# A decoder layer on one core: the last batch's feed-forward in two halves of 256 tokens

## What was changed

Only the last batch's feed-forward is changed, and with it the hand-written orders.

- The router's result (PJ), the entmax chain, AT, the gates, Z1G, ZH, ZL, the inner blocks and Z2 of the last batch come twice, for tokens 0 to 255 and 256 to 511. EN 7 to EN 13 are the parts of the second half's chain, with a semaphore en_step_b of its own; each half has 35 steps (the steps that go tile by tile come two at a time in place of four). H 8 to H 15 and ZM 8 to ZM 15 are the second half's, on 256 columns. The four gelu buffers become eight of half the width.
- POOL gets two power steps per half (half_power) in place of two, and they stand between the LN3 powers in its queue. keep is gone for the last batch: Y adds to res3 itself.
- The last batch is stored in two pieces of 256 KB, each after its own Y.
- All six order lists are written anew. Around the tail's start: Z2 and Y of the batch before come earlier among DVE's steps, OT 3 stands ahead of Z1G and ZL, X2 0 and X2 1 between H 0 and H 1, ZM 0 and ZM 1 among the first S. In the cross-attention: both LN3A of the first half ahead of SU 7, X3 and PJ of the first half ahead of O 3's last parts, EN 0 and EN 1 ahead of O 3, EN 2 and EN 3 ahead of the second LN3A.

The diff, cut to its core (the lists from the place where the halves begin):

```diff
 TAIL_PE
+    (8, "T", 5, 0), (8, "O", 2, 0), (8, "O", 2, 1), (8, "O", 2, 2), (8, "H", 2, 0), (8, "X3", 0, 0), (8, "T", 6, 0),
+    (8, "X3", 1, 0), (8, "O", 2, 3), (8, "O", 3, 0), (8, "T", 7, 0), (8, "O", 3, 1), (8, "PJ", 0, 0), (8, "PJ", 0, 1),
+    (8, "O", 3, 2), (8, "O", 3, 3), (8, "H", 3, 0), (8, "H", 4, 0), (8, "H", 5, 0), (8, "ZM", 2, 0), (8, "ZM", 3, 0),
+    (8, "X3", 2, 0), (8, "X3", 3, 0), (8, "H", 6, 0), (8, "H", 7, 0), (8, "PJ", 1, 0), (8, "ZM", 4, 0),
+    (8, "PJ", 1, 1), (8, "ZM", 5, 0), (8, "ZM", 6, 0), (8, "ZM", 7, 0), (8, "Z1", 0, 0), (9, "Y", 0, 0),
+    (9, "Y", 1, 0), (9, "AT", 0, 0), (9, "G", 0, 0), (9, "G", 1, 0), (8, "Z1", 1, 0), (9, "H", 0, 0), (9, "H", 1, 0),
+    (9, "H", 2, 0), (9, "H", 3, 0), (9, "ZM", 0, 0), (9, "H", 4, 0), (9, "ZM", 1, 0), (9, "AT", 1, 0), (9, "H", 5, 0),
...
+    (9, "ZM", 6, 0), (9, "ZM", 7, 0), (9, "G", 2, 0), (9, "G", 3, 0), (10, "Y", 0, 0), (9, "H", 8, 0), (9, "H", 9, 0),
...
+    (9, "ZM", 14, 0), (9, "ZM", 15, 0), (10, "Y", 1, 0))
 TAIL_DVE
+    (8, "OT", 0), (8, "OT", 1), (8, "EN", 6), (8, "Y", 0), (8, "ON", 0), (8, "ON", 1), (8, "Y", 1), (8, "OT", 2),
+    (8, "WO", 0), (8, "LN2S", 0), (8, "LN2S", 1), (8, "OT", 3), (8, "Z1G", 0), (8, "LN2M", 0), (8, "ZL", 0),
+    (8, "LN2A", 0), (8, "LN2A", 1), (8, "ON", 2), (8, "ON", 3), (8, "X2", 0), (8, "X2", 1), (8, "WO", 1),
...
+    (8, "O", 1), (8, "LN3S", 0), (8, "LN3S", 1), (8, "LN3M", 0), (8, "LN3A", 0), (8, "LN3A", 1), (8, "SU", 7),
+    (8, "O", 2), (8, "X3", 0), (8, "LN3S", 2), (8, "X3", 1), (8, "EN", 0), (9, "EN", 1), (8, "O", 3), (8, "LN3S", 3),
+    (8, "LN3M", 1), (9, "EN", 2), (9, "EN", 3), (8, "LN3A", 2), (8, "LN3A", 3), (8, "X3", 2), (8, "X3", 3),
+    (9, "EN", 4), (9, "EN", 5), (8, "EN", 7), (9, "EN", 8), (9, "EN", 9), (9, "Z2", 0), (9, "EN", 10), (9, "EN", 6),
+    (9, "EN", 11), (9, "Y", 0), (9, "Z1G", 0), (9, "Y", 1), (9, "ZL", 0), (9, "EN", 12), (9, "EN", 13), (10, "Z2", 0),
+    (9, "Z1G", 1), (9, "ZL", 1), (10, "Y", 0), (10, "Z2", 1), (10, "Y", 1))
...
-            for g in (B - 3, B - 2, B - 1):
+            for g in (B - 3, B - 2):
                 store(At(None, g))
-            sp.wait_ge(out_done, 16 * B)
+            for n in range(2):
+                taken(sp, At(None, B + 1), "Y", n)
+                sp.dma_start(out[B - 1:B].rearrange("a (t p) d -> p (a t) d", p=P)[:, 2 * n:2 * n + 2], res3[:, 2 * n:2 * n + 2]
+                             ).then_inc(out_done, 16)
+            sp.wait_ge(out_done, 16 * (B + 1))
...
+        def half_of(g, kind, i, per):
+
+            h = i // per if closing(g, kind) else 0
+            return h, slice(D * h, D * h + D) if closing(g, kind) else slice(0, N)
...
-            def up(g, m):
-
+            def up(g, i):
+                m = i % 8
+                h, tok = half_of(g, "H", i, 8)
                 if m == 0:
-                    pe.wait_ge(zl, g.times(1, 0))
-                y = fill(pe, g, "H", m)
+                    pe.wait_ge(zl, g.times(1, h))
+                y = fill(pe, g, "H", i)[:, 0:tok.stop - tok.start]
...
-            def entmax(g, part):
+            def entmax(g, part, h):
                 V = nc.vector
+                last = is_last(g)
+                steps = en_step_b if h else en_step
+                ts = slice(2 * h, 2 * h + 2) if last else slice(0, TT)
...
+            def half_power(g, h, n):
+
+                steps, base = (en_step_b, 0) if h else (en_step, g.times(EN, 0))
+                gp.wait_ge(steps, base + (EN_VAR, EN_HALF - 5)[n])
+                v = en_vec(h)
+                G.tensor_tensor(v[:, (4, 9)[n], :], v[:, 3, :], half[:, n, 0:2], ALU.pow
+                                ).then_inc((en_rstd, en_sqrt)[n], 1)
...
                 if project:
                     deviation(0, g + 3)
+                if is_last(g):
+                    half_power(g, 0, 0)
                 deviation(2, g, (1,) if is_last(g) else (0,))
+                if is_last(g):
+                    half_power(g, 0, 1)
...
-            entmax_powers(At(None, B - 1))
-            keep(At(None, B - 1))
+            half_power(At(None, B - 1), 1, 0)
+            half_power(At(None, B - 1), 1, 1)
```

More of the change, by code:

```diff
@@ L1120, in z1, with turn_a @@
                                 for k in range(KT)]).then_inc(y_full, 1)
-            def turn_a(g):
-                pe.wait_ge(en_step, g.times(EN, 0))
-                y = fill(pe, g, "AT", 0)
-                for t in range(TT):
-                    last = nc.tensor.transpose(y[0:2 * E, P * t:P * t + P],
+            def turn_a(g, i):
+                h, cols = half_of(g, "AT", i, 1)
+                if closing(g, "AT"):
+                    pe.wait_ge(*((en_step_b, EN_HALF) if h else (en_step, g.times(EN, EN_HALF - EN))))
+                else:
+                    pe.wait_ge(en_step, g.times(EN, 0))
+                y = fill(pe, g, "AT", i)
+                for t in range(TT)[cols.start // P:cols.stop // P]:
+                    last = nc.tensor.transpose(y[0:2 * E, P * t - cols.start:P * t + P - cols.start],
@@ L1152, in result @@
             def result(g, n):
-                pe.wait_ge(z2_taken, g.times(1, -1))
+                pe.wait_ge(z2_taken, g.times(1, -1 + (n if closing(g, "Y") else 0)))
                 y = fill(pe, g, "Y", n)
@@ L1202, in task @@
                     if kind == "PJ":
-                        router(g, part)
+                        router(g, 2 * i + part)
                     if kind == "Z1":
@@ L1622, in x_sums, with step, count @@
                 nc.vector.reciprocal(cst[:, n, 2, :], cst[:, n, 1, :]).then_inc(c_rcp, 1)
-            en_n = [0]
-            def step(ins):
-                en_n[0] += 1
-                ins.then_inc(en_step, 1)
-            def entmax(g, part):
-                V = nc.vector
+            en_n = [0, 0]
+            def entmax(g, part, h):
+                V = nc.vector
+                last = is_last(g)
+                steps = en_step_b if h else en_step
+                ts = slice(2 * h, 2 * h + 2) if last else slice(0, TT)
+                tiles = range(TT)[ts]
+                nt = len(tiles)
+                en_x_, en_s_, en_c_, en_m_, seg_ = ((en_half(ap[:], h) if last else ap[:])
+                                                    for ap in (en_x, en_s, en_c, en_m, seg))
+                v_ = en_vec(h) if last else en_v[:]
+                def step(ins):
+                    ins.then_inc(steps, 1)
+                    en_n[h] += 1
+                def count():
+                    return en_n[h] if h else g.times(EN, en_n[h])
@@ L1634, in after, with row @@
                 def after():
-                    dve.wait_ge(en_step, g.times(EN, en_n[0]))
+                    dve.wait_ge(steps, count())
                 def after_apart():
-                    wait_apart(dve, dve_passed, en_step, g.times(EN, en_n[0]))
+                    wait_apart(dve, dve_passed, steps, count())
                 def flat(ap):
                     return ap.rearrange("p a b -> p (a b)")
+                def row(k):
+                    return en[:, k, ts]
                 if part == 0:
-                    en_n[0] = 0
@@ L1651, in entmax @@
+                    s = row(1)
+                    V.tensor_reduce(s, y, axis=AX, op=ALU.add).then_inc(done(g, "PJ", h), 1)
+                    taken(dve, g, "PJ", h)
+                    step(V.tensor_reduce(v_[:, 0, :], s, axis=AX, op=ALU.add))
                     after()
-                    step(V.scalar_tensor_tensor(out=en[:, 0], in0=ln_bc(en_v[:, 0, :], E), scalar=-1.0 / E, in1=s,
+                    step(V.scalar_tensor_tensor(out=row(0), in0=ln_bc(v_[:, 0, :], E), scalar=-1.0 / E, in1=s,
@@ L1664, in entmax @@
                     after_apart()
-                    for q in range(TT):
-                        step(V.max(en_x[:, 0, q, 0:8], en[:, 3, q, :]))
+                    for n, q in enumerate(tiles):
+                        step(V.max(en_x_[:, 0, n, 0:8], en[:, 3, q, :]))
                     after_apart()
-                    for q in range(TT):
-                        step(V.match_replace(en[:, 1, q, :], en_x[:, 0, q, 0:8], en[:, 3, q, :], -1e30))
+                    for n, q in enumerate(tiles):
+                        step(V.match_replace(en[:, 1, q, :], en_x_[:, 0, n, 0:8], en[:, 3, q, :], -1e30))
@@ L1670, in entmax @@
                     after_apart()
-                    for q in range(TT):
-                        step(V.max(en_x[:, 0, q, 8:16], en[:, 1, q, :]))
+                    for n, q in enumerate(tiles):
+                        step(V.max(en_x_[:, 0, n, 8:16], en[:, 1, q, :]))
                 if part == 2:
-                    dve.wait_ge(en_rstd, g.times(1, 1))
+                    dve.wait_ge(en_rstd, g.times(1, 1 + h))
                     after()
-                    step(V.tensor_tensor(en_s[:, 0], en_x[:, 0], ln_bc(en_v[:, 4, :], E), ALU.mult))
@@ L1721, in entmax @@
-                    step(minus(en_v[:, 5, :], en_v[:, 7, :], en_v[:, 9, :]))
```

(9 more changed lines are left out.)

166 lines of the change are left out of this document (94 added, 72 removed), and 150 rows, old and new, of tables (LAST_ACT, LAST_DVE, LAST_PE, TAIL_ACT).

## The computation

```python
x = x + attention(layernorm(x), 16 heads)            # self-attention, two masked score entries
x = x + cross_attention(layernorm(x), ctx)           # 16 heads of 64, 64 context rows per batch
n = layernorm(x)                                     # the feed-forward, below
a = entmax15(layernorm_noaffine(n @ proj))           # per token over 16 experts
h = gelu(((n,1) @ Win1 * (a @ C1)) @ Wout1.T)        # rank 128 -> 1024 features
y = ((h,1) @ Win2 * (a @ C2)) @ Wout2.T              # 1024 -> rank 128 -> 256
x = x + y
```

## The kernel as it stood

| | us |
|---|---|
| runs before | 1083.95, 1092.02, 1093.68 (median 1092.02) |
| profiled execution | 1085.39 |
| its span, first to last instruction | 1083.6 |
| granted TensorE clock, mean over the span | 0.981 |
| PE busy / DVE / ACT / POOL | 1000.3 / 766.6 / 619.3 / 149.2 |

### One profiled run, no edit

One profiled execution on the slowest core, in us unless ns is written; L12 is line 12 of the kernel. 1 busy time (PEld: TensorE's weight loads), 2 busy tenths in 40 slices (PEclk: granted clock), 3 DMA queues, 4 the chain that ended last, 5 costly groups with the idle time before them and its releaser, 6 DMA issues.

```text
span 1083.6 us, 16347 instructions
## 1 busy us (share of the span) xinstructions
PE 1000.3 (92%) x5310; PEld 573.8 (53%) x5310; DVE 766.6 (71%) x1575; ACT 619.3 (57%) x848; POOL 149.2 (14%) x174
## 2 busy tenths in 40 slices
PE   5889998999989999899999998999889998998997
PEld 4434433546545745465555645474546544555764
DVE  3557554788788768876797669876897688637762
ACT  2345664654546666566647665666666656654532
POOL 2000000022011300121012200230012102111321
PEclk9899998999989999999999999999999999999999
DMA  6588675543230042111511051114211140021001
GB/s 159 149 238 255 187 222 164 170 146 108 55 113 12 21 155 61 50 31 31 183 52 29 12 180 44 35 25 140 75 49 30 30 166 21 1 107 50 1 1 39
DMA packets 91288, 97.41 MB, mean 90 GB/s; under 512 B 10547, under 2 KB 76790, under 8 KB 89174
## 3 DMA queue, kind: packets, MB, share of 16 engines
q1 hardware_dynamic: 91222, 96.63, 30.1%
HBM read 41.34 MB, written 29.36 MB: 65 GB/s over the span
## 4 chain that ended last, share of the span: by engine, by line
PE 66%; DVE 18%; issue 6%; ACT 4%; SPq 3%; DMA 1%; POOL 1%; DVEq 0%; ACTq 0%
PE y_ps L913 22%; PE x_ps L913 16%; PE pv_ps L913 8%; PE sm_ps L913 7%; PE st_ps L913 7%; DVE mx L1527 6%; PE y_ps L1073 3%; SPq L774 2%; PE y_ps L1040 1%; DVE stat L1547 1%; ACT probs L1336 1%; DMA pt<-in_L_xattn_w_out 1%; DVE x1t_lo L1517 1%; ACT xt_hi L1336 1%; DVE xt_lo L1517 1%
## 5 line engine op out<-in xcount | busy, mean ns | idle before, releaser
L1527 DVE TENSOR_REDUCE mx<-sm_ps 128x2 f32<-128x1024 f32 x256 | 312.7, 1221 | 123.6 <-PE sm_ps L913 118.4
L1336 ACT ACTIVATE probs<-st_ps 128x1024 f32<-128x1024 f32 x256 | 261.7, 1022 | 157.9 <-PE st_ps L913 141.6
L913 PE MATMUL pv_ps<-probs,v_all 128*32 128x512 f32 x1024 | 137.8, 616 | 0.4 <-ACT o_t L1336 0.4
L913 PE MATMUL sm_ps<-k_st,q_st 50*128 50x512 f32 x512 | 121.9, 471 | 12.7 <-DVE mx L1527 5.2
L913 PE MATMUL st_ps<-q_st,k_st 52*128 52x512 f32 x512 | 120.9, 467 | 6.6 <-ACT probs L1336 6.1
L913 PE MATMUL x_ps<-b_cat,pt 128*128 128x256 f32 x448 | 114.7, 388 | 0.3 <-ACT pt L1336 0.2
L913 PEld LDWEIGHTS sm_ps<-k_st,q_st 50*128 50x128 f32 x512 | 48.7, 186 | 108.0 <-DVE mx L1527 47.4
L913 PEld LDWEIGHTS st_ps<-q_st,k_st 52*128 52x128 f32 x512 | 48.6, 185 | 88.4 <-issue 44.4
L913 PEld LDWEIGHTS x_ps<-b_cat,pt 128*128 128x128 f32 x448 | 79.9, 189 | 23.2 <-issue 8.7
L913 PE MATMUL y_ps<-a_cat,xt_hi 128*128 128x512 f32 x240 | 83.6, 430 | 5.7 <-DVE xt_lo L1517 4.9
L677 POOL TENSOR_TENSOR px<-px,cst 128x512 f32<-128x512 f32 x56 | 58.0, 1043 | 197.1 <-DVE cst L1622 197.1
(11 more groups left out here) (300 smaller groups left out, 1696.2 us busy)
## 6 DMA issues: line engine op xcount, KB each, us to landing
a_scr<-a_cat SPq DMA_DIRECT2D x32, 512.0 KB, 5.1
a_cat<-a_scr SPq DMA_DIRECT2D x8, 2048.0 KB, 8.1
q_st<-qk_hi SPq DMA_DIRECT2D x128, 64.0 KB, 2.3
k_st<-qk_hi SPq DMA_DIRECT2D x128, 64.0 KB, 2.3
b_scr<-b_cat SPq DMA_DIRECT2D x8, 1024.0 KB, 5.2
b_cat<-b_scr SPq DMA_DIRECT2D x8, 1024.0 KB, 9.7
xa<-in_x SPq DMA_DIRECT2D x9, 512.0 KB, 3.7
q_st<-qk_lo SPq DMA_DIRECT2D x64, 64.0 KB, 2.3
```

Of the source, the lines that this page charges most:

```text
L913: return nc.tensor.matmul(dst, lhs, rhs, start=start, stop=stop, **kw)
L1336: return nc.scalar.activation(dst, src, f, **kw)
L1527: nc.vector.tensor_reduce(mx[:, c % 2, :].rearrange("p (m x) -> p m x", m=2)[:, :, col], sm_ps[:], axis=AX, op=ALU.max).then_inc(sm_taken, 1)
```

## Timing with the edit

The kernel now needs 0.78% less time.

The changed kernel takes 1080.95 us in the median (1074.1 to 1089.01), the kernel before beside it 1091.34 (1083.95 to 1096.14): a ratio of 0.9922, 95% interval 0.9902 to 0.9943, or 8.5 us of 1091.3 (6.2 to 10.7). The medians themselves are 10.4 us apart; the 8.5 of the ratio is what the text goes by from here on. The profiled execution took 1082.92 us (span 1081.1). That is only 2.5 us under the profiled execution of before, which was one of the quickest of its kernel; the two traces are therefore compared by stretches, not by their spans.

The account below looks back on a forecast made before the run. PE's queue was taken as the bound (busy 1000.3 of 1083.6 us). Six terms, 3.0 + 1.2 + 1.5 - 2.0 + 0.8 + 0 = 4.5 us, counted from 1088.7 between profile and median, gave 1084 us; range 1076 to 1093.

Parts of the forecast that it names:

- 997 to 1011: Around the tail's start: PE's idle time and slow matmuls fall from 6.3 to 3.3 us, gain 3.0 (0 to 4.5).
- 1036 to 1048: Late cross-attention to LN3: PE's idle time falls from 1.8 to about 0.6 us, gain 1.2 (-1.5 to 2.0).
- Slow clock at 1048: Behind the router's small matmuls: full-size matmuls in between avoid PE's lower clock, gain 1.5 us (0 to 1.7).
- The closing: Last feed-forward: PE idles 3.7 us beside DVE's half chains, for 1.7 before; gain -2.0 (-4.5 to 0).
- The end: After PE's last matmuls: half-wide Z2 and a last store of 256 KB gain 0.8 us (0.3 to 1.2).
- The lists: Rewritten orders LAST_PE, LAST_ACT, LAST_DVE, where PE idles little from 924 to 964: gain 0 us (-1.5 to 1.5).
- both chains covered: Rival for the two entmax chains: DVE gets through ahead of PE, 9 us gained, 1080 us; chance 0.17.
- Starved closing: Rival ahead of H 0: PE idles over 3 us in one piece, then runs at 1.2 GHz; 1093 us, chance 0.13.
- the early gain does not come: Rival at the tail's start: keep also delays LN2A, the 3.0 us are lost; 1087 us, chance 0.25 (shared).
- the change doesn't do what it says: Rival at the router: PJ 0 is ready too late, the 4.0 us head start is lost; 1088, within the shared 0.25.

Follow-up runs that it names:

- e4: Changed kernel's orders up to X3 of the last batch, but that batch's feed-forward whole (one entmax chain, keep, one store): 0.9978, 1088.9 us.
- e1: Kernel before with only the changed LAST lists (iteration 7), the seam fitted: 0.9987, 1089.9 us.
- e2_old_last: Changed kernel with the LAST lists (iteration 7) of the kernel before, the seam fitted: 0.9931, 1083.8 us.
- e10: Changed kernel with OT 3 on DVE back behind Z1G 0 and ZL 0: 0.9913, 1081.8 us.
- e11: The changed kernel itself, run again for comparison: 0.9920, 1082.6 us.
- e3: Kernel before with LN2S 0, LN2S 1 and OT 3 moved ahead of Z1G 0 and ZL 0 on DVE: 1.0009, 1092.3 us.
- e6: Kernel before with keep of the last batch but one moved behind LN2's powers on POOL: 0.9987, 1089.9 us.
- e5: Changed kernel without the first half's head start (PJ 0, EN 0 to EN 3 behind X3 3, its power behind LN3's): 0.9940, 1084.8 us.
- e9: Changed kernel with the first half's chain let through to ZL 0 and keep of the last batch but one behind LN2's powers: 0.9889, 1079.2 us.

## Review

### Why the prediction was right, and where its sum was wrong

The time lies in the range, but the sum did not hold: 4.5 us were forecast, 8.5 came, and they came from other terms. The runs give this ladder: lists of iteration 7 1.4, then the orders of the tail 1.0 more (e4 less e1), then the halves 6.1, with the half-wide Z2 and the split store (changed less e4). The sum had 0, some 3 to 4, and 1.5 or less. The first two steps are within their intervals of nothing; the third is not, though barely: the intervals of e4 and the changed kernel meet at 0.9944 and 0.9943. The traces carry it, 55.63 for 49.07.

1. *997 to 1011, 3.0.* As a loss of PE it came true: from the last probabilities to EX 7 PE idles 3.6 us with the tail's orders (e2_old_last: 46.45 less 42.82 busy) and 6.7 before (48.06 less 41.41). But the stretch became only 1.6 us shorter: PE is busy 1.4 us longer in it, with ZM 0 and ZM 1, which now stand ahead of EX 7. The wait for z_lo was 1.63 for an expected 2.1. In the time at the end the term could not be measured: 1.0009, 0.9987, and e10 beside e11. What failed here is the step from "PE idles 3.0 us less" to "the end comes 3.0 us sooner": EX 7 gained 0.9 (e3), 0.7 (e6) and 1.6 us. Behind EX 7 the distances to the end are alike in e1, e3 and e6 (55.16 to 55.36), so by the traces that much arrives, and no more.
2. *1036 to 1048, 1.2.* PE idles 0.4 there and not 1.8: right as a loss. In the same stretch behind EX 7 e4 idles 0.7, and H 0 comes no sooner for it.
3. *Slow clock at 1048, 1.5.* The clock is 1.00 there, but the order is not what did it. e1, e3 and e6 have the order of before at this place, and in all three the clock is 1.00 too; four passes of ZM behind the router take 1.96 us in e1 and not 3.09. The slow stretch belonged to the one profiled execution (last section), and the term had nothing to win. The 1.4 us that PE has in hand there it then waits for Z2 (1.37 in e1).
4. *The closing, -2.0.* This is the mis-sized term. The idle pieces ahead of H 0 are 0.78, 0.46, 0.17 and 0.24, 1.65 and not 3.2: DVE took 11.2 us from EN 4 to ZL 0 as forecast (11.9), but PE had 10.7 of work beside it (from H 6 at 1048.59 to H 0 at 1060.97, less the 1.65) and not 9.5. More than that, it was set against the wrong thing. I took the 1.69 of before for all that the whole chain costs, and counted the head start only as cover for PE. In the runs with the whole feed-forward DVE's chain sets most of EX 7 to H 0; with the first half's chain begun 7.8 us sooner than in e4, H 0 comes 5.5 us sooner, 4.3 of them by the head start (e5). No run has the halves behind the tail's old orders, so what terms 1 to 3 are worth together with the halves is not shown.
5. *The end, 0.8.* 0.26 from Z2 and 0.86 from the store: 1.1, of which the store was put at 0.5.
6. *The lists, 0.* Right.

Two more things pushed the forecast up. The profiled execution of before was quick: in it the first inner block ran at full clock, 15.7 us from H 0 to PE's last matmul, where the four other traces with the whole feed-forward have 17.0 to 17.3. And the three runs were no two pairs; the times of before spread evenly from 1084 to 1096, with the clock. Set against a typical closing the accounts meet: EX 7 to the end falls from 55.4 (mean of e1, e3, e4, e6) to 49.05, which is 6.3, and with the 1.6 up to EX 7 that makes 7.9 beside the measured 8.5. So that 1081 fell near the forecast of 1084 is in part luck: a term that was no loss (1.5) and one that came only in half (3.0) stood in for a gain that the sum had as a loss (-2.0).

Of the rivals, both chains covered (1080) came nearest: the second chain is wholly covered, the first but for 1.65 us. Starved closing did not come: no idle piece exceeds 0.8 us from 1014 on. e5 made its condition, 4.00 us idle in one piece, and its clock, 0.72; the Trainium skill's rule that idle gaps bring the clock down (TensorE: Matmul & The Clock Gate, HAM oscillation) agrees with that row and with e4's 3.26 us and 0.74. It does not account for every slow stretch: behind H 0 the clock is 0.90 to 0.91 in e1, e3 and e6, where no idle piece behind EX 7 exceeds 1.7 us. The rival's time was 1093; e5 took 1084.8. That the early gain does not come (0.25) is neither shown nor excluded: PE's idle time fell as forecast, EX 7 gained half of it, and the times can't resolve the rest. Its mechanism, keep in the way of LN2A, appears in e6 and e9, where keep comes later, and not in the changed kernel. The head start did come (EN 0 stands 7.8 us sooner than in e4), so the rival that the change doesn't do what it says fell. The Trainium skill's advice against many small instructions (VectorE: DVE Perf Modes, The TRN2 errata) held for the step's price, 0.19 us for 32 elements and 0.22 for 64, and not for the sum: DVE's second chain lies under PE's work.
